# An experts stage rescheduled: order of tile sizes, place of the gate/up conversions, of the transposes and of the scatters

## The diff under test

In the schedule, an expert's smaller tiles come first and not last (`mark` becomes a count of smaller tiles from the front). ScalarE and VectorE convert the first third of a tile's gate/up weights in the down phase of the tile before, and thirds 1 and 2 within their own tile, ahead of the down weights. The eight transposes are one run, between the hidden parts 0 and 1. GpSimd issues the four scatters of the tile before last between the gathers (after 11, 13, 15 and 16 of them), and not after all 16. The sync engine reads the schedule first, loads gate, the rows' entries, up, then down, and waits no more for the down weights at the end of a tile.

```diff
--- before.py
+++ after.py
...
@@ -1046,11 +1042,8 @@
             do(dve.tensor_tensor(spared[:, :, :], spare[:, :].unsqueeze(2).to_broadcast([P, E, LESS]),
                                  less_steps[:, :].unsqueeze(1).to_broadcast([P, E, LESS]), ALU.is_ge))
             do(dve.tensor_reduce(halves[:, :], spared[:, :, :], AX.X, ALU.add))
-            do(dve.tensor_reduce(pairs[:, :], spared[:, :, 1:LESS:2], AX.X, ALU.add))
-            do(dve.tensor_tensor(whole[:, :], tiles[:, :], halves[:, :], ALU.subtract))
-            do(dve.tensor_tensor(mark0[:, 0, :], whole[:, :], pairs[:, :], ALU.add))
-            do(dve.tensor_tensor(mark0[:, 1, :], tiles[:, :], pairs[:, :], ALU.subtract))
-            do(dve.tensor_scalar(mark[:, :, :], mark0[:, :, :], 0.0, None, ALU.max))
+            do(dve.tensor_reduce(mark[:, 1, :], spared[:, :, 1:LESS:2], AX.X, ALU.add))
+            do(dve.tensor_tensor(mark[:, 0, :], halves[:, :], mark[:, 1, :], ALU.subtract))
 
 
             do(dve.tensor_tensor(own[:, :, :], expert[:, 0, :].unsqueeze(2).to_broadcast([P, SCHED_COLS, E]),
@@ -1060,10 +1053,10 @@
                                      mark[:, n, :].unsqueeze(1).to_broadcast([P, SCHED_COLS, E]), ALU.mult))
             do(dve.tensor_reduce(tile_mark[:, :, :].rearrange("p a c -> p (a c)"),
                                  own_mark[:, :, :, :].rearrange("p a c e -> p (a c) e"), AX.X, ALU.add))
-            do(dve.tensor_tensor(past[:, :, :], index[:, :].unsqueeze(1).to_broadcast([P, 2, SCHED_COLS]),
-                                 tile_mark[:, :, :], ALU.subtract))
-            do(dve.tensor_scalar(smaller[:, :, :], past[:, :, :], 0.0, None, ALU.is_ge))
-            do(dve.tensor_scalar(over[:, :, :], past[:, :, :], 0.0, None, ALU.max))
+            do(dve.tensor_tensor(smaller[:, :, :], index[:, :].unsqueeze(1).to_broadcast([P, 2, SCHED_COLS]),
+                                 tile_mark[:, :, :], ALU.is_lt))
+            do(dve.tensor_tensor(over[:, :, :], index[:, :].unsqueeze(1).to_broadcast([P, 2, SCHED_COLS]),
+                                 tile_mark[:, :, :], ALU.min))
             do(dve.tensor_tensor(lost[:, :], over[:, 0, :], over[:, 1, :], ALU.add))
             do(dve.tensor_scalar(slots[:, :], index[:, :], float(SLOT_ROWS), None, ALU.mult))
             do(dve.scalar_tensor_tensor(out=slots2[:, :], in0=lost[:, :], scalar=-float(HALF_QUARTER), in1=slots[:, :],
@@ -1143,7 +1136,7 @@
         GU_BANK = banks[0:6]
         D_BANK = (banks[6:8], banks[0:2], banks[2:4], banks[6:8])
 
-        ROWS_AFTER = (0, 2, 5)
+        GATHERS_BETWEEN = ((0, 11), (11, 13), (13, 15), (15, 16))
 
         gu_loaded, d_loaded, entry_loaded = sem("gu_loaded"), sem("d_loaded"), sem("entry_loaded")
         gathered, scattered = sem("gathered"), sem("scattered")
@@ -1176,17 +1169,20 @@
             def scheduled(t, word, most):
                 return sp.value_load(sched_row[0:1, bass.ds(SCHED_WORDS * t + word, 1)], min_val=0, max_val=most)
 
-            def load_entries(t):
-                first_row = scheduled(t, FIRST_ROW, TABLE_PAD)
+            def load_entries(t, first_row):
                 wait(sp, rows_made, t)
                 for k in range(KQ):
                     sp.dma_start(entry_in[k * QUAD:(k + 1) * QUAD, :, :].rearrange("r (e m) two -> r e (m two)", m=2),
                                  table[bass.ds(first_row, SLOT_ROWS), :].rearrange("(e r m) two -> r e (m two)", r=QUAD, m=2)
                                  ).then_inc(entry_loaded, 16)
 
-            def load_rows(t):
-
-                first_row = scheduled(t, FIRST_ROW, TABLE_PAD)
+            def rows_of(t):
+                return (scheduled(t, FIRST_ROW, TABLE_PAD),
+                        [scheduled(t, TAIL_ROW + half, TABLE_PAD + SLOT_ROWS - HALF_QUARTER) for half in range(2)])
+
+            def load_rows(t, rows):
+
+                first_row, tail_rows = rows
                 wait(sp, scattered, 16 * Q * t)
                 for k in range(KQ):
                     half, m = divmod(k, 2)
@@ -1196,54 +1192,53 @@
                                                                                    )[half, m, :, 0:Q - 1, :]
                                  ).then_inc(entry_kept, 16)
                 for half in range(2):
-                    tail_row = scheduled(t, TAIL_ROW + half, TABLE_PAD + SLOT_ROWS - HALF_QUARTER)
                     for m in range(2):
                         k = 2 * half + m
                         sp.dma_start(entry_now[k * QUAD:(k + 1) * QUAD, Q - 1, :],
-                                     table[bass.ds(tail_row, HALF_QUARTER), :].rearrange("(r m) two -> m r two", m=2)[m, :, :]
+                                     table[bass.ds(tail_rows[half], HALF_QUARTER), :].rearrange("(r m) two -> m r two", m=2)[m, :, :]
                                      ).then_inc(entry_kept, 16)
 
             def expert_of(t):
 
-                e = sp.value_load(sched_row[0:1, bass.ds(SCHED_WORDS * t + EXPERT, 1)], min_val=0, max_val=E - 1)
+                e = scheduled(t, EXPERT, E - 1)
                 first = isinstance(t, int) and t == 0
-                only = {} if first else {"cond": sp.value_load(sched_row[0:1, bass.ds(SCHED_WORDS * t + CHANGED, 1)], min_val=0, max_val=1)}
+                only = {} if first else {"cond": scheduled(t, CHANGED, 1)}
                 return e, only
 
-            def load_gate_up(t):
-                e, only = expert_of(t)
-                wait(sp, gulo_ready, MC * t)
-                for n, w in enumerate(weights_v):
-                    for k in range(KQ):
-                        sp.dma_start(gu_raw[k * QUAD:(k + 1) * QUAD, n, :, :],
-                                     w[bass.ds(e, 1), k, :, :, :].rearrange("e r c m -> r (e c) m"), **only
-                                     ).then_inc(gu_loaded, 16)
-
-            def load_down(t):
-                e, only = expert_of(t)
+            def load_gate_or_up(t, n, expert):
+                e, only = expert
+                if n == 0:
+                    wait(sp, gulo_ready, MC * t)
+                for k in range(KQ):
+                    sp.dma_start(gu_raw[k * QUAD:(k + 1) * QUAD, n, :, :],
+                                 weights_v[n][bass.ds(e, 1), k, :, :, :].rearrange("e r c m -> r (e c) m"), **only
+                                 ).then_inc(gu_loaded, 16)
+
+            def load_down(t, expert):
+                e, only = expert
                 wait(sp, dlo_ready, MC * t)
                 sp.dma_start(d_raw[:, :, :], down_v[bass.ds(e, 1), :, :, :].rearrange("e p c d -> p (e c) d"), **only
                              ).then_inc(d_loaded, 16)
 
             def tile(t):
-                load_entries(t)
-                load_gate_up(t - 1)
-                load_rows(t - 2)
-                load_down(t - 1)
-                hold(d_loaded, 16 * t)
+                entries, expert, rows = scheduled(t, FIRST_ROW, TABLE_PAD), expert_of(t - 1), rows_of(t - 2)
+                load_entries(t, entries)
+                load_gate_or_up(t - 1, 0, expert)
+                load_rows(t - 2, rows)
+                load_gate_or_up(t - 1, 1, expert)
+                load_down(t - 1, expert)
 
             used = used_tiles(sp)
-            load_entries(0)
-            load_gate_up(0)
-            load_entries(1)
-            load_down(0)
+            expert = expert_of(0)
+            load_entries(0, scheduled(0, FIRST_ROW, TABLE_PAD))
+            for n in range(2):
+                load_gate_or_up(0, n, expert)
+            load_entries(1, scheduled(1, FIRST_ROW, TABLE_PAD))
+            load_down(0, expert)
             tile(2)
             tiles_from(sp, 3, used, tile)
-            load_entries(used)
-            load_gate_up(used - 1)
-            load_rows(used - 2)
-            load_down(used - 1)
-            load_rows(used - 1)
+            tile(used)
+            load_rows(used - 1, rows_of(used - 1))
             hold(d_loaded, 16 * used)
             hold(entry_loaded, 16 * KQ * (used + 1))
             hold(entry_kept, 16 * 2 * KQ * used)
@@ -1258,41 +1253,44 @@
                 pool.wait_ge(semaphore, value)
                 pool.sem_inc(fence["pool"], 1)
 
-            def gather(t):
-
-                hold(rows_made, t + 1)
-                hold(xt_ready, DC * t)
-                for m in range(RUNS):
+            def gather(t, runs):
+
+                if runs[0] == 0:
+                    hold(rows_made, t + 1)
+                    hold(xt_ready, DC * t)
+                for m in runs:
                     pool.indirect_dma_start(
                         out=xg[:, m, :], out_offset=None, in_=quarter_rows,
                         in_offset=bass.IndirectOffsetOnAxis(ap=gather_row[:, m:m + 1], axis=0),
                         bounds_check=KQ * (T + SLOT_ROWS) - 1, oob_is_err=True).then_inc(gathered, 16)
 
-            def scatter(t):
-
-                hold(entry_kept, 16 * 2 * KQ * (t + 1))
-                hold(scattered, 16 * Q * t)
```

(105 more changed lines are left out.)

## The program it belongs to

```python
def _L0_ffn_ref(hidden_states, gate_kernel, gate_proj, up_proj, down_proj):   # T = 8192, D = 1024, M = 384, E = 32
    x2d = hidden_states.reshape(T, D)
    routing_weights = jax.nn.softmax(x2d @ gate_kernel, axis=-1)
    routing_weights, selected_experts = jax.lax.top_k(routing_weights, 8)
    routing_weights = routing_weights / jnp.sum(routing_weights, axis=-1, keepdims=True)
    sort_idx = jnp.argsort(selected_experts.reshape(-1))
    sorted_inputs = jnp.take(x2d, sort_idx // 8, axis=0)
    ...
    w0 = jax.lax.ragged_dot(sorted_inputs, gate_proj, group_sizes)
    w1 = jax.lax.ragged_dot(sorted_inputs, up_proj, group_sizes)
    expert_out = jax.lax.ragged_dot(jax.nn.silu(w0) * w1, down_proj, group_sizes)
    ...
# x is (16, 512, 1024), ctx_512 is (16, 512, 256)
x = x + _L0_xattn_ref(_layernorm(x), ctx_512, ctx_512, Wc, bc)
x = x + _L0_ffn_ref(_layernorm(x), gate_kernel, gate_proj, up_proj, down_proj)
```

## The kernel as it stood

| | |
|---|---|
| time, median of 3 runs | 9858.56 us (9858.04 to 9864.73) |
| the profiled execution | 9862.36 us, its span 9860.6 us |
| PE busy in the span | 9187.2 us (93%) |
| DVE / ACT / POOL busy | 6714.2 / 4618.6 / 5224.5 us |

### One profiled run, no edit

One profiled execution on the slowest core, in us unless ns is written; L12 is line 12 of the kernel. 1 busy time (PEld: TensorE's weight loads), 2 busy tenths in 40 slices (PEclk: granted clock), 3 DMA queues, 4 the chain that ended last, 5 costly groups with the idle time before them and its releaser, 6 DMA issues.

```text
span 9860.6 us, 163648 instructions
## 1 busy us (share of the span) xinstructions
PE 9187.2 (93%) x44592; PEld 7658.6 (78%) x44593; DVE 6714.2 (68%) x11583; ACT 4618.6 (47%) x7714; POOL 5224.5 (53%) x5081
## 2 busy tenths in 40 slices
PE   7888888888887799999999999999999999999999
PEld 5666666666665688888888888888888888888888
DVE  7888888888887565666655566656666566656565
ACT  6677677767775233333333333333433333333333
POOL 2343344434443465666655566656666555656554
PEclk9999999999998899999999999999999999999999
DMA  2111111111110455455544555545555454654554
GB/s 76 36 38 36 36 36 39 36 36 36 41 37 27 102 123 110 110 117 124 127 108 106 112 128 113 113 105 124 125 116 113 105 112 108 131 114 110 111 118 94
DMA packets 582616, 884.13 MB, mean 90 GB/s; under 512 B 321809, under 2 KB 395537, under 8 KB 582034
## 3 DMA queue, kind: packets, MB, share of 16 engines
q0 software_dynamic: 209920, 604.72, 27.7%
q1 hardware_dynamic: 372242, 274.31, 10.9%
HBM read 1031.23 MB, written 375.92 MB: 143 GB/s over the span
## 4 chain that ended last, share of the span: by engine, by line
PE 52%; issue 5%; DVE 3%; POOL 3%; DMA 3%; SPq 1%; ACT 1%; POOLq 0%; DVEq 0%; ACTq 0%
PE bank L1473 34%; PE bank L1494 17%; DMA out_rows<-rows_out,entry_now 2%; POOL xg L1266 2%; POOL out_rows L1278 1%; DVE gu_lo L1390 1%; DVE xT_lo L1384 1%; DVE xT L1379 1%; DVE h L1402 0%; DMA entry_now<-slot_table 0%; SPq L1194 0%; DVE h_hi L1405 0%; DVE rows_out L1414 0%; ACT gu_hi L1312 0%; DVE h_lo L1407 0%
## 5 line engine op out<-in xcount | busy, mean ns | idle before, releaser
L1266 POOL DMA_INDIRECT xg<-xn_rows,gather_row x2304 | 2965.9, 1287 | 2449.3 <-DVE xT L1379 1785.1
L1473 PE MATMUL bank<-xT_hi,gu_hi 128*128 128x512 f32 (+2 forms) x6912 | 2561.5, 371 | 109.6 <-DVE xT_lo L1384 95.4
L1473 PE MATMUL bank<-xT_hi,gu_lo 128*128 128x512 f32 (+2 forms) x6912 | 2544.8, 368 | 2.0 <-issue 2.0
L1473 PE MATMUL bank<-xT_lo,gu_hi 128*128 128x512 f32 (+2 forms) x6912 | 2544.6, 368 | 0.0
L1323 ACT ACTIVATE gated<-bank 128x512 f32<-128x512 f32 x432 | 258.6, 599 | 3110.7 <-PE bank L1473 3110.7
L1473 PEld LDWEIGHTS bank<-xT_hi,gu_hi 128*128 128x128 f32 x6912 | 1299.2, 188 | 308.9 <-issue 79.9
L1473 PEld LDWEIGHTS bank<-xT_hi,gu_lo 128*128 128x128 f32 x6912 | 1299.5, 188 | 161.9 <-issue 2.7
L1473 PEld LDWEIGHTS bank<-xT_lo,gu_hi 128*128 128x128 f32 x6912 | 1300.1, 188 | 156.9
L1402 DVE TENSOR_TENSOR h<-bank,gated 128x512 f32<-128x512 f32 x432 | 297.7, 689 | 1548.2 <-ACT gated L1323 1548.1
L1494 PE MATMUL bank<-d_hi,h_hi 128*128 128x512 f32 x3162 | 1244.3, 394 | 45.9 <-DVE h_lo L1407 45.8
L1494 PE MATMUL bank<-d_hi,h_lo 128*128 128x512 f32 x3162 | 1233.5, 390 | 0.0
(11 more groups left out here) (161 smaller groups left out, 15247.1 us busy)
## 6 DMA issues: line engine op xcount, KB each, us to landing
gu_raw<-in_L_ffn_gate_proj SPq DMA_DIRECT2D x576, 384.0 KB
gu_raw<-in_L_ffn_up_proj SPq DMA_DIRECT2D x576, 384.0 KB
d_raw<-in_L_ffn_down_proj SPq DMA_DIRECT2D x144, 1536.0 KB
xg<-xn_rows,gather_row POOLq DMA_INDIRECT x2304
x_t<-in_x SPq DMA_DIRECT2D x64, 512.0 KB
out_rows<-x SPq DMA_DIRECT2D x64, 512.0 KB, 2.6
xn_rows<-xn SPq DMA_DIRECT2D x64, 512.0 KB
entry_in<-slot_table SPq DMA_DIRECT2D x580, 4.0 KB
```

Source lines behind the costliest of these rows:

```text
L1266: pool.indirect_dma_start(out=xg[:, m, :], out_offset=None, in_=quarter_rows, in_offset=bass.IndirectOffsetOnAxis(ap=gather_row[:, m:m + 1 ...
L1473: last = nc.tensor.matmul(bank[:, 0:cols], w[:, c, n, j * P:(j + 1) * P], v[:, c, 0:cols], start=(c == 0 and w is gu_hi and v is xT_hi), s ...
```

## A guess before measuring

TensorE was taken to set the time in the experts stage, so only its idle time could be won: about 18, 7 and 5 us off three waits, 9858.6 - 30 = 9828 us, range 9800 to 9857 us.

## On the chip

About level: a run takes 0.12% more time than it did.

| | before | after |
|---|---|---|
| time, median (40 runs each) | 9860.27 us | 9871.69 us |
| profiled execution, its span | 9862.36, 9860.6 us | 9878.63, 9876.9 us |
| PE / DVE / ACT / POOL busy | 9187.2 / 6714.2 / 4618.6 / 5224.5 us | 9187.5 / 6692.6 / 4635.4 / 5233.0 us |

The ratio after to before is 1.0012, with a 95% interval of 1.0007 to 1.0017: 11 us slower. No engine's busy time differs by more than 22 us (a busy time holds stretches at a lower clock and stretched issues too), so the time is to be looked for in waits, and in what the clock does behind them.

What follows compares the result with a forecast made beforehand.

Steps and rivals of the forecast that it cites:

- scatters start sooner: On GpSimd: earlier scatters, with entries loaded before the up weights, cut TensorE's 10.1 us of idle time for rows_out by about 5.
- rival: TensorE waits 1 us for gate/up piece 1 in half of 144 tiles, held gathers add as much: about 9890 us; slower 0.11.
- Waits for h_lo: TensorE's 39.5 us idle for hidden parts: only earlier transposes stand before part 2 on VectorE, so half goes, about 18 us.
- Waits for xT_lo and rows_out: TensorE's 18.5 and 10.1 us idle for transposed rows and scatter rows, to shrink by about 7 and 5 us.
- The other side: Strongest way to a slower kernel: gate/up piece 1, converted within its tile, comes late 8 to 11 us in; about 9890 us; 0.11.
- the three waits: TensorE's idle time for h_lo, xT_lo and rows_out, 68.1 us in all, of which 30 us was to be won.
- The start and the end: In the experts stage: the first tile becomes shorter and the last longer, taken as even, with no us in the sum.

## Looking back

### Why the prediction was wrong

The prediction was 9828 us (9800 to 9857), 30 us faster; measured was 9871.7 us, 11 us slower.

**The main cause.** Putting the four scatters between the gathers. A tile's last five gathers then stand in GpSimd's queue behind three scatters, so they go out while the next tile already runs. The median last gather was issued 3.0 us after the next tile's start before, and 9.8 us after it with the change; in ten tiles, each the third small one of its expert, it was 18.5 to 22.2 us. VectorE waited 309 us for gathered rows (85 before), did the hidden activations behind them late, and TensorE stood 2.5 to 6.8 us at the start of the down phase in those ten. With this one part undone the changed kernel took 9824.2 us, 36 faster than before; with this one part alone the old kernel took 10060.5 us, 196 slower. What the three scatters cost the gathers is mostly their own issue time and not a wait for rows: 5.0 us in the old kernel with this part alone, 13.2 us in the ten tiles, where GpSimd waited for no rows at all.

**Taken as a gain: the scatters' new place.** The prediction counted "scatters start sooner" among the reasons for a gain of 5 us, and gave their place ahead of the gathers no cost in its sum. This is the step that failed. It named gathers held behind scatters only in its rival, at as much again as 72 us of waits for weights (and that rival does not add up: 9828 and twice 72 is 9972 us, not the 9890 stated). The profile had the warning: VectorE already waited 26 times for gathered rows, 85 us in all, so in some tiles the gathers had no slack to give. The early scatters earned nothing: with all gathers first again TensorE's waits for rows_out were gone as well.

**Waits for h_lo (the low part of the hidden activations), to fall from 39.5 by about 18 us.** With the gathers in time they fell to 1.7 us: the direction was right for that kernel and the size too small. In the change as made they rose to 46.7 us, 16 waits for 65, ten of them long.

**Waits for xT_lo and rows_out, to fall by 7 and 5 us.** They went altogether, from 18.5 and 10.1 us.

**The other side, TensorE waiting a third into a tile for the weights' second third.** This happened once, 2.7 us in the last tile. Another wait came that the prediction did not name: for the first third, before the first product behind each of 48 tiles of 384 rows. The two make 22.9 us, where the rival had 72.

**That it came near with one part undone.** The 36 us gained then is close to the 30 us forecast, but in part by chance: the three waits fell by 66 us and not 30, while 25.8 us of waits for gu_lo and 16 us in the first three tiles came new.

**The start and the end, taken as even.** The end was. The start lost 13.4 us: with tiles of 384, 448 and 512 rows in front, TensorE's sequencer spent 9.7 us in two branches between tiles 1 and 2 and TensorE idled 11.25 us. With the old tile order in the changed kernel the first three tiles took 18 us less over their undisturbed lengths.

**Not in the sum: where the gain came from.** The run of eight transposes frees the single row buffer early; split again it cost 62 us more with the scatters between and 30 us more without. Small tiles first give the next expert's weights a full tile to arrive in; with the old order the changed kernel was 56 us slower. The prediction counted neither.

**Not in the sum: the clock.** In or just behind the long waits the granted clock fell to half. After 3350 us, the end of the program left out, the record of the clock has one such stretch before (3.4 us) and eleven after (64.9 us). Nine of them, 51.2 us, belong to the ten long waits, and 12.9 us of that passed while TensorE still waited. At half the pace some 19 us are lost in the other 38; with the waits themselves, 45 us, that is the 65 us by which these ten tiles are too long.

**What stays open.** How much of the ten waits is due to the issues that VectorE stretched to 9.97 us. Breaking its run of subtractions shortened them to 6.57 us, but delayed the transposes by 3.4 us, and the kernel got slower (9897.8 us). An edit that changes the one without the other was not tried. By the traces alone, as an estimate: the stretch is 8.4 us, and without it the last gathers of the ten tiles would come 10 to 14 us into the tile, where other small tiles of the same kernel had no pause. So in the changed kernel it probably took both, the place and the stretch; in the old kernel with the scatters moved the place alone was enough. The later conversions and the sync engine's new order were never run alone; what each is worth is not shown.

### What to carry to other kernels

On an engine that works its queue in order, look not at how busy it is but at what stands behind each wait: work that a near consumer needs must not stand behind work whose output nobody awaits soon, even if that work is ready to go. A wait of TensorE of some microseconds can cost more than itself where its clock falls: here ten waits of 45 us made ten tiles 65 us longer, a single one up to twice its length. When a change has several parts that meet in one queue, cost each alone: here parts worth tens of microseconds each were hidden by one line of order.

### What the runs showed of the hardware

- An indirect DMA issue on GpSimd takes 1.0 us (gather) or 1.6 us (scatter) undisturbed and is stretched by subtractions on VectorE that read two operands in SBUF: 9.97 us over a run of two gate/up and three down subtractions (8.1 us), 6.57 us over the gate/up two alone (4.5 us), 4.85 us for a gather over the down three (3.5 us, kernel before). It ended 0.9 to 1.5 us after the run did; under one issue of 9.97 us, from 4365.4 us on, no DMA moved from 4368 to 4375 us. The Trainium skill, "SBUF — State Buffer", section "Who interferes with whom", says that a VectorE instruction with two SBUF inputs contends with a GpSimd instruction that reads SBUF; these traces agree, and show it for the issue of an indirect DMA.
- An idle time of TensorE of 2.5 to 6.8 us at the start of a down phase came with 3.4 or 6.8 us at half clock (1.2 GHz for 2.4) in nine of ten cases of the changed kernel, beginning up to 3.0 us before its end or up to 1.0 us after it; of three idle times of 2.2 to 2.8 us in the kernel before one did, the shortest.
- Five branches of TensorE's sequencer between the products' code for the three sizes took 3.4 to 5.0 us in the changed kernel, all before the third tile; the median branch at those lines took 0.17 and 0.20 us, and no later one over 1 us. That it is the first pass over the code that costs is a reading of this, not tested.
